# Graph network: the zeroing of the adjacency table issued by GpSimd in one row

### What does this kernel compute?

```python
edge_index = jnp.stack([src, dst])
h = jnp.maximum(_layernorm(x), 0.0)
x = x + _L0_gnn_ref(h, edge_index, edge_attr_32, ...)      # segment_sum(edge_attr, src), then an MLP
h = jnp.maximum(_layernorm(x), 0.0)
x = x + _L1_gnn_ref(h, edge_weight, edge_attr_3, edge_index, ...)  # msg(features[src]) added at dst
h = jnp.maximum(_layernorm(x), 0.0)
x = x + _L2_gnn_ref(h, edge_index, edge_weight)            # 3 rounds, norm * out[row] summed by col
h = jnp.maximum(_layernorm(x), 0.0)
x = x + _L3_gnn_ref(h, edge_index, ...)                    # 3 rounds with counts and a batch norm
```

### What does the change do?

The transfers that zero the table leave ScalarE's program. GpSimd issues the small one for the spare rows and then all 40 pieces in a row, in ascending order of address, after it has set up its constants and before it waits for them to land. Each still moves the same 2000 KB in the same form. ScalarE's steps hold no transfer any more, and its two loops over the steps become one.

```diff
@@ GpSimd, behind the constants
+            pool.wait_ge(s_zero, 1)
+            pool.wait_ge(s_in["idxT"], 32)
+            pool.wait_ge(s_in["idx"], 32)
+            pool.wait_ge(s_in["w"], 16)
+            pool.dma_start(both[BIG:BIG + 4 * P, :].rearrange("(p c) o -> p (c o)", p=P),
+                           zeros[:, 0:8]).then_inc(s_zeroed, 16)
+            for t in range(2 * ZERO_PIECES):
+                pool.dma_start(both[t * (BIG // ZERO_PIECES // 2):(t + 1) * (BIG // ZERO_PIECES // 2), :]
+                               .rearrange("(p i c) o -> p i (c o)", p=P, i=2),
+                               zeros[:, 0:BIG // ZERO_PIECES // P // 2].unsqueeze(1)
+                               .broadcast_to([P, 2, BIG // ZERO_PIECES // P // 2])).then_inc(s_zeroed, 16)
@@ ScalarE
-            act.wait_ge(s_zero, 1)
-            act.wait_ge(s_in["idxT"], 32)
-            act.wait_ge(s_in["idx"], 32)
-            act.wait_ge(s_in["w"], 16)
-            act.dma_start(both[BIG:BIG + 4 * P, :].rearrange("(p c) o -> p (c o)", p=P),
-                          zeros[:, 0:8]).then_inc(s_zeroed, 16)
-
-            def zero_piece(t, half):
-                lo = half * (BIG // 2)
-                act.dma_start(both[ds(t * (BIG // ZERO_PIECES // 2) + lo, BIG // ZERO_PIECES // 2), :]
-                              .rearrange("(p i c) o -> p i (c o)", p=P, i=2),
-                              zeros[:, 0:BIG // ZERO_PIECES // P // 2].unsqueeze(1)
-                              .broadcast_to([P, 2, BIG // ZERO_PIECES // P // 2])).then_inc(s_zeroed, 16)
-
-            for t in range(4):
-                for half in range(2):
-                    zero_piece(t, half)
...
             phase0(0, 0, 0)
-            zero_piece(4, 0)
             phase0(1, 1, 0)
-            zero_piece(4, 1)
             std()
             phase0(2, 2, 0)
-            zero_piece(5, 0)
             act.wait_ge(s_rlen2, 1)
             act.activation(rlen[:, :], rinv[:, :], ACT.Sqrt).then_inc(s_rlen, 1)
             phase0(3, 3, 0)
-            zero_piece(5, 1)
-            with act.Fori(1, ZERO_PIECES // 2 - 2) as u:
-                for k4 in range(4):
-                    zero_piece(u * 2 + 4 + k4 // 2, k4 % 2)
-                    phase0(u * 4 + k4, k4, u)
-            with act.Fori(ZERO_PIECES // 2 - 2, STEPS // 4) as u:
+            with act.Fori(1, STEPS // 4) as u:
                 for k4 in range(4):
                     phase0(u * 4 + k4, k4, u)
```

### Where does the old version spend its time?

The page is one execution under the profiler, slowest core; times in us unless marked ns, Lnnn a source line. Parts: engine busy times, 40 slices in busy tenths (PEclk is TensorE's granted clock), DMA queues, the critical chain, the costliest instruction groups (busy, mean ns, idle before and its releaser), DMA issues.

```text
span 3920.5 us, 69572 instructions
## 1 busy us (share of the span) xinstructions
PE 3201.6 (82%) x18485; PEld 2344.3 (60%) x18485; DVE 2876.4 (73%) x6330; ACT 2551.2 (65%) x3663; POOL 2157.3 (55%) x1582
## 2 busy tenths in 40 slices
PE   2788888888868788999999999999999855466776
PEld 2665555555546666777787878787878511122232
DVE  6889999999966766999999999999999711110112
ACT  3899999999945555777878778787877422210000
POOL 0026667666638888888888888888888500000000
PEclk7899999999978888999999999999999887788888
DMA  8963223222222222223333333333333499998975
GB/s 335 382 247 40 37 40 40 37 41 40 37 38 37 36 34 34 47 49 50 48 51 49 50 48 51 48 51 48 51 48 51 121 428 427 428 371 369 395 292 205
DMA packets 290499, 512.66 MB, mean 131 GB/s; under 512 B 152903, under 2 KB 203208, under 8 KB 282776
## 3 DMA queue, kind: packets, MB, share of 16 engines
q1 hardware_dynamic: 118120, 258.09, 18.8%
q0 software_dynamic: 137984, 39.44, 13.7%
q10 hardware_dynamic: 34352, 214.65, 13.2%
HBM read 360.07 MB, written 151.93 MB: 131 GB/s over the span
## 4 chain that ended last, share of the span: by engine, by line
POOL 40%; DMA 33%; issue 14%; PE 6%; DVE 4%; ACT 1%; ACTq 1%; another core or an unknown queue 1%; POOLq 0%; SPq 0%; DVEq 0%
POOL both L483 23%; DMA both<-kept 19%; POOL kept L492 17%; DMA adj_c<-kept 4%; PE ps L890 4%; DMA big<-adj_c 3%; DMA big<-adj_w 2%; DMA big<-both 2%; PE ps L915 1%; DMA adj_c<-prod 1%; DVE prod L1068 1%; DMA attr<-in_ea 1%; DMA kept<-keys_dram 1%; DMA adj_w<-kept 1%
## 5 line engine op out<-in xcount | busy, mean ns | idle before, releaser
L483 POOL DMA_INDIRECT both<-kept x784 | 1305.9, 1666 | 658.8 <-DMA both<-big 248.2
L799 PE MATMUL ps<-prod,big 128*128 128x170 f32 x7840 | 1248.5, 321 | 142.8 <-DVE prod L1058 142.6
L799 PEld LDWEIGHTS ps<-prod,big 128*128 128x128 f32 x7840 | 1200.0, 199 | 260.2 <-DVE prod L1058 251.2
L492 POOL DMA_INDIRECT kept<-feat_dram,kept x784 | 846.6, 1080 | 292.5 <-issue 181.9
L804 PE MATMUL ps<-prod,onehot 128*128 128x416 f32 x3136 | 801.5, 388 | 219.8 <-DVE prod L1068 135.9
L581 ACT ACTIVATE big<-iota_b,kept 128x256 f32<-128x256 f32 (+1 forms) x1568 | 915.0, 654 | 0.0
L1068 DVE SCALAR_TENSOR_TENSOR prod<-iota_a,kept,prod 128x832 fp32r<-128x832 f32 x784 | 806.1, 1080 | 48.7 <-DVE prod L1084 47.5
L804 PEld LDWEIGHTS ps<-prod,onehot 128*128 128x128 f32 x3136 | 549.8, 194 | 445.1 <-DVE prod L1068 373.3
L586 ACT ACTIVATE big<-big 128x2560 f32<-128x2560 f32 x196 | 458.1, 2337 | 400.4 <-PE ps L799 400.4
L853 PE MATMUL ps<-w2mix,kept 65*128 65x384 f32 x1568 | 567.2, 504 | 28.7 <-ACT kept L630 21.9
L1220 DVE TENSOR_REDUCE kept<-kept 128x80 f32<-128x1280 f32 x392 | 561.5, 1472 | 0.0
(11 more groups left out here) (170 smaller groups left out, 2482.6 us busy)
## 6 DMA issues: line engine op xcount, KB each, us to landing
both<-big ACTq DMA_DIRECT2D x40, 2000.0 KB, 9.8
big<-both SPq DMA_DIRECT2D x50, 1600.0 KB, 12.3
big<-adj_c ACTq DMA_DIRECT2D x48, 800.0 KB, 12.6
big<-adj_c SPq DMA_DIRECT2D x48, 800.0 KB, 12.1
adj_c<-kept ACTq DMA_DIRECT2D x42, 800.0 KB, 36.8
adj_w<-kept ACTq DMA_DIRECT2D x32, 800.0 KB, 39.1
big<-adj_w SPq DMA_DIRECT2D x32, 800.0 KB, 12.1
big<-adj_w ACTq DMA_DIRECT2D x32, 800.0 KB, 11.8
```

The source lines that it names most:

```text
L483: pool.indirect_dma_start(both, bass.IndirectOffsetOnAxis(ap=sc_idx[:, c:c + 1], axis=0), sc_val[:, c // 2, c % 2, :], None, bounds_check= ...
L492: pool.indirect_dma_start(gath[:, s % 2, k, :], None, feat_dram, bass.IndirectOffsetOnAxis(ap=src_i[:, 4 * s + k:4 * s + k + 1], axis=0), ...
L799: mm = pe.matmul(part_sums(n, part, width), onehot[:, q, k, mine], prod[:, q, k, 0:HI[n] * width], start=False, stop=False, skip_group_che ...
```

### How long did it take before?

| | |
|---|---|
| time, median of 3 runs | 3931.82 us (3930.38 to 3939.63) |
| span of the profiled execution | 3920.5 us |
| PE, DVE busy | 3201.6 us (82%), 2876.4 us (73%) |
| ACT, POOL busy | 2551.2 us (65%), 2157.3 us (55%) |
| DMA of the core, mean | 131 GB/s, 512.66 MB |
| pieces of zeros | 40 of 2000 KB, 9.8 us from issue to landing (median) |

### What did the forecast say?

The prediction took ScalarE to set the pace of the first stage, until about 1082 us. It summed 3932 - 4 (zeroing ends earlier) - 3 (issues) + 10 (x) + 2 (small loads) = 3937 us, range 3913 to 3962 us.

### Faster or slower?

The edit cost 0.56% of the run time.

| | before | after |
|---|---|---|
| time, median | 3931.79 us (3930.38 to 3939.63) | 3958.16 us (3942.52 to 3959.51) |
| span of the profiled execution | 3920.5 us | 3957.0 us |
| ratio after/before | | 1.0056 (95%: 1.0037 to 1.0076) |
| first add of GpSimd starts | 253.9 us | 228.8 us |
| GpSimd idle before its first gather | 53.6 us | 114.4 us |

The kernel is slower by 0.37% to 0.76%, 26 us by the medians. The zeros land earlier, and everything behind them comes later. In the profiled executions the lag is 29.7 us when the feature table is stored and 26.8 us at the last add.

The account below looks back on a forecast made before the run.

Parts of the forecast that it names:

- an earlier start of the adds: GpSimd before the gathers: worth nothing by itself, since its 320 adds are fixed and its 53.6 us idle merely grows.
- the end of the zeroing: First stage: zeros end near 215 us instead of 253 us, ScalarE's share rises from 0.86 to 0.97, about 4 us gained.
- the 215 us forecast: Zeroing of the table: 82 MB at 401 GB/s need some 205 us, so in one row they end near 215 us.
- 3 us for the issues that ScalarE loses: ScalarE under the zeroing: 32 issues, 17 us of engine time, go; steps mostly wait for attributes and keys, so 3 us gained.
- the heavier start: Loads at the start, behind pieces that never stop: x about 10 us later, the small loads behind it about 2 us more.
- 10 us on x: Load of x at the start: lands perhaps 10 us later than 63.2 us, all of it on the path.
- 2 us on the loads behind it: Small loads behind x, 60 to 120 us: with the DMA share full and not 0.78, about 2 us more.
- the likeliest case: Whole kernel: time within 0.3% of before, chance 0.5, against faster 0.2 and slower 0.3.
- The other side that the prediction named: First stage: x shares engines as before, attribute waits don't grow, removed issues count in full (-17 - 4): 3911 us; faster 0.2.

### Why was the prediction right in its direction and too small in its size?

**The cause.** The change makes the kernel slower, by 26 us by the medians (ratio 1.0056, 1.0037 to 1.0076), because GpSimd sends the 82 MB of zeros without a gap while the first stage still needs its small loads. While pieces are queued, a load gets about one row through for each 8000-byte row of a piece; the kernel before ran out of pieces from 61.4 to 73.1 us, as ScalarE issued none while it waited for x, and its loads went through then. x landed at 79.4 us and not at 63.2 us, the 12 loads of weights behind it took 28 us to issue and not 6, and the keys queued behind them held ScalarE for 14.5 us at step 4. ScalarE and VectorE set the pace of this stage, so its lag of 34.4 us at step 4 went to the end, less what came back. With the same transfers from the same GpSimd queue, but at the pace of before, the kernel took 3924.1 us against 3927.9 us of the kernel before in that session, level within the noise (ratio 0.9989 to 1.0018). That run shows that the missing gaps are the cause, and not the engine that issues. With the last 32 pieces held only until x had landed the kernel was level with before too (1.0002, 0.9978 to 1.0026).

**Right: an earlier start of the adds is worth nothing.** The prediction said that GpSimd has 53.6 us to spare and that its number of adds ahead of the gathers is fixed, so the idle time would grow. The first add started 25 us earlier (228.8 us), and the wait for the feature table grew from 53.6 to 114.4 us.

**Right: the end of the zeroing frees the steps for about 4 us.** Between steps 20 and 32 the changed kernel won 5.0 us. That the size fits is partly luck: the zeroing ended 25 us earlier and not 38, but the steps were late, so that those from about 21 on ran free of it and not from about 32 on. The zeros ended near 229 us and not at the 215 us forecast; the DMA moved 422 GB/s, but the kernel's own loads and the first 60 us at 372 GB/s took their part.

**Not borne out: 3 us for the issues that ScalarE loses.** With the pieces issued by GpSimd at the old pace the feature table was stored 4 us later than before and not earlier, although ScalarE lost 17 us of issuing; a gain of 3 us lies within the noise of the times. ScalarE's waits for keys in the first 260 us rose from 17.7 to 24.4 us, so at least a part of the freed time became waiting. The Trainium skill, page "DMA: Bandwidth & Descriptors", section "Rules for kernel authors", says that spreading transfers over issuing engines brings no bandwidth and saves only issue time; the traces agree: from 20 to 50 us, with pieces queued all the time, the core moved 421 GB/s with ScalarE issuing and 420 GB/s in the changed kernel with GpSimd.

**Wrong: the size of the heavier start.** The prediction had seen that x and the loads behind it would wait longer behind pieces that never stop, and this is the term that was mis-sized. The prediction put 10 us on x and 2 us on the loads behind it; the trace has 34.4 us by step 4. Of these 16.2 are x. Another 4.8 are the loads of step 2 behind it: VectorE waited 4.78 us for the attributes, and ScalarE at the same time 4.11 us for the keys. The last 13.5 came between steps 3 and 4, with the keys queued behind the weights. So the loads behind x cost 18 us and not 2. The 2 us came from a mean, the DMA share of 0.78 from 60 to 120 us, as if a fuller engine slowed small loads in proportion; but before the change the share was 0.58 from 64 to 92 us, just where these loads went through. In the changed kernel SP needed 2.3 us for each of the 12 small loads (28.1/12) and before 0.5 us (6.2/12). With 34.4 in place of 12, nothing for the issues and 5 for the end of the zeroing, the sum at the table would have been about 29 us, and the trace has 29.7. That gap is why the likeliest case was set at no change over 0.3% while the outcome was slower. The other side that the prediction named, 3911 us with x no later and the attribute waits no longer, did not come: x was 16.2 us later, and VectorE's waits for attributes in the first 260 us grew from 13.4 to 24.5 us.

**What rows cost.** x is 3200 rows of 128 bytes, 200 for each of 16 DMA engines, and under the unbroken zeroing it took 67.7 us. In the DMA records its rows moved from 17.7 to 78.4 us, 0.30 us for each of the 200, and the record of an 8000-byte row of a piece lasts 0.302 us. From 30 to 70 us SP's queue sent 2193 rows of x and GpSimd's queue 2193 packets, 2065 of them rows of pieces. With the same bytes in 128 rows, all else left, x landed in 11.4 us, of which its rows moved for 5.2 us, VectorE did not wait for it, and the kernel took 3916.2 us, 0.3% below the kernel before (0.9950 to 0.9987). So what x waited for was the turns of its rows. The Trainium skill, page "DMA: Bandwidth & Descriptors", section "Queues, rings and completion order", says that each DMA engine goes round its queues and takes a whole packet, typically some 9 to 17 descriptors, from one before it turns to the next. The round is what the trace shows, but the turn in it is a single row: from 30 to 70 us the sixteenth row of x after any other starts 308 ns later in the median, one row for each of the 16 engines, and close to half of the rows start within 10 ns of the one before, which the rows of one engine, 13 ns each and one behind the other, could not do.

**Not foreseen: the steps are slower beside unbroken pieces.** Where the last 32 pieces were held until x and the weights had landed, the start was 9 us ahead of the kernel before at step 4, but steps 4 to 20 took 113.3 us against 98.2 us and the table was stored 9 us later than before. Steps 8 to 20 took 74.6 us in the changed kernel, 76.8 and 79.0 us with the pieces held, and 75.0 us with wide rows of x, all beside unbroken pieces; they took 70.2 us before and 67.4 us with GpSimd at the old pace. In these steps ScalarE waited for keys for 13 to 17 us in the first four kernels and for 8 and 6 us in the last two. The steps 4 to 8 add to it only where pieces were held (34 us, against 28 us before and 24 us in the changed kernel); why, was not isolated.

### What carries over to other kernels?

A bulk transfer that has time to spare should be let out in pieces at the pace of the work it runs beside: here GpSimd's idle time of 53.6 us says that it could have ended some 53 us later at no cost (not run), and sent in one row it cost 26 us. Before moving issues off an engine, see whether they were what held back the bulk; here ScalarE's steps were the throttle. And count the rows of the loads at the start, not their bytes: the same 400 KB in wide rows brought the feature table 39.9 us forward, and made even the unbroken zeroing faster than the kernel before.

### What did the runs show of the hardware that was not expected?

- Two queues with rows waiting took turns packet by packet, whatever the size: 2193 rows of 128 bytes against 2193 packets of the pieces (2065 of 8000 bytes) from 30 to 70 us, and 1651 against 1649 packets from 30 to 60 us in the kernel before.
- A load of 400 KB beside a stream of 8000-byte rows at some 420 GB/s took 67.7 us in rows of 128 bytes and 11.4 us in rows of 3200 bytes.
- The engine that issues it is held too: SP stood for 42.8 us in the issue of the load behind x, and for 1.7 us when x had wide rows. Loads queued behind a load of many rows are late even in being issued.
- GpSimd issued 40 pieces of 2 MB in 31 us (2.7 us each in the median when in a row, 0.67 us each when paced) and was then free, while the last of them landed 192 us after its issue.
